# Core areas of 129 by 127 pixels turned like a pinwheel (137 pairs of blocks for 145), and the first 24 pairs transformed in stage one and kept

**Profiler page.** The page is one execution under the profiler, slowest core; times in us unless marked ns, Lnnn a source line. Parts: engine busy times, 40 slices in busy tenths (PEclk is TensorE's granted clock), DMA queues, the critical chain, the costliest instruction groups (busy, mean ns, idle before and its releaser), DMA issues.

```text
span 942.2 us, 10236 instructions; the slowest of 8 cores (939.0 to 942.2 us)
## 1 busy us (share of the span) xinstructions
PE 603.4 (64%) x3779; PEld 559.2 (59%) x3779; DVE 809.0 (86%) x873; ACT 403.9 (43%) x688; POOL 68.3 (7%) x83
## 2 busy tenths in 40 slices
PE   0000000000020199999999999999999999999996
PEld 0000000000010199898989999999999999999655
DVE  3877797779767837898899999999999999999894
ACT  0000000000010024454767877877778678677522
POOL 0000000000000000001023011020110120110101
PEclk9999999999999999999999999999999999999999
DMA  8999999999999512227399679699598887798817
GB/s 243 336 343 342 337 337 336 338 341 334 323 342 322 187 58 68 68 60 107 87 162 200 151 166 238 171 220 230 157 258 191 221 201 192 183 232 217 197 71 209
DMA packets 61493, 206.68 MB, mean 219 GB/s; under 512 B 27828, under 2 KB 29956, under 8 KB 41732
## 3 DMA queue, kind: packets, MB, share of 16 engines
q1 hardware_dynamic: 43348, 157.46, 50.5%
q0 software_dynamic: 18096, 48.57, 28.7%
HBM read 155.68 MB, written 25.17 MB: 192 GB/s over the span
## 4 chain that ended last, share of the span: by engine, by line
PE 51%; DMA 28%; DVE 15%; issue 4%; ACT 1%; SPq 1%; DVEq 0%; POOL 0%; ACTq 0%
DMA t_buf<-in_x_all 27%; PE ps L691 8%; PE ps L628 8%; PE ps L656 6%; PE ps L657 6%; PE ps L658 6%; DVE acc L1152 6%; DVE y L1064 5%; PE ps L746 3%; PE ps L723 2%; PE ps L724 2%; PE ps L725 2%; PE ps L726 2%; PE ps L727 2%; PE ps L641 2%
## 5 line engine op out<-in xcount | busy, mean ns | idle before, releaser
L1152 DVE SCALAR_TENSOR_TENSOR acc<-t_buf,taps,acc 128x2048 f32<-128x2048 f32 (+4 forms) x216 | 385.3, 1788 | 3.6
L1064 DVE BATCH_NORM_STATS2 y<-t_buf 128x6 f32<-128x512 f32 x384 | 236.6, 681 | 61.4 <-DMA t_buf<-in_x_all 61.1
L628 PE MATMUL ps<-dft_s,xt 128*128 128x128 f32 x870 | 124.2, 280 | 253.0 <-DMA xt<-in_x_px 253.0
L628 PEld LDWEIGHTS ps<-dft_s,xt 128*128 128x128 f32 x870 | 118.4, 195 | 259.2 <-DMA xt<-in_x_px 254.2
L784 ACT ACTIVATE bx_hi<-ps 128x384 fp32r<-128x384 f32 x145 | 71.9, 496 | 304.1 <-PE ps L628 300.4
L656 PE MATMUL ps<-wi_hi,bx_hi 128*128 128x384 f32 x435 | 159.4, 366 | 3.6 <-DVE tf L1117 2.3
L658 PE MATMUL ps<-wi_hi,bx_lo 128*128 128x384 f32 x435 | 147.1, 338 | 0.0
L657 PE MATMUL ps<-wi_lo,bx_hi 128*128 128x384 f32 x435 | 147.1, 338 | 0.0
L691 PE MATMUL ps<-dftt_s,tf 128*128 128x128 f32 (+1 forms) x816 | 106.6, 275 | 7.2 <-DVE tf L1117 7.2
L691 PEld LDWEIGHTS ps<-dftt_s,tf 128*128 128x128 f32 x816 | 103.0, 191 | 10.5 <-DVE tf L1117 10.4
L1117 DVE TENSOR_TENSOR tf<-ps,fil 128x384 f32<-128x384 f32 x145 | 79.9, 552 | 27.3 <-PE ps L658 25.6
(11 more groups left out here) (74 smaller groups left out, 600.5 us busy)
## 6 DMA issues: line engine op xcount, KB each, us to landing
t_buf<-in_x_all SPq DMA_DIRECT2D x94, 1024.0 KB, 16.4
xt<-in_x_px SPq DMA_DIRECT2D x72, 384.0 KB, 5.1
y<-in_x_own POOLq DMA_DIRECT2D x18, 1024.0 KB, 12.7
out<-y SPq DMA_DIRECT2D x18, 1024.0 KB, 8.5
tmp<-tmp POOLq DMA_DIRECT2D x12, 1024.0 KB, 9.1
acc<-tmp POOLq DMA_DIRECT2D x12, 1024.0 KB, 8.7
t_buf<-in_x_all SPq DMA_DIRECT2D x8, 256.0 KB, 14.7
y<-in_x_own POOLq DMA_DIRECT2D x3, 600.0 KB, 13.6
```

Of the source, the lines that this page charges most:

```text
L628: mm = nc.tensor.matmul(dft_bank(n)[:, k * P:(k + 1) * P], xt[:, u % XRING, q, k * P:(k + 1) * P], dft_s[:], start=(k == 0), stop=(k == KT ...
L1064: ins = nc.vector.bn_stats(bnst[:, at:at + 6], ring[:, n % RING, i * BN:(i + 1) * BN])
L1152: nc.vector.scalar_tensor_tensor(dst, src, weight, dst, ALU.mult, ALU.add).then_inc(tap[k], 1)
```

**Timings so far.**

- time, median of 3: 939.34 us
- the profiled execution's own time: 943.98 us
- its span, slowest core: 942.2 us (cores 939.0 to 942.2)
- TensorE (PE) busy: 603.4 us, 64%
- VectorE (DVE) busy: 809.0 us, 86%
- ScalarE (ACT) busy: 403.9 us, 43%
- chain that ended last: PE 51%, DMA 28% (27% of it the image's ring), DVE 15%
- moved by DMA: 206.68 MB

**Computes.**

```python
# x (2, 384, 256, 256), P = 8
t = einsum('bchw,oc->bohw', gn(x), w_in)           # gn: group norm, 32 groups of 12 channels, over the whole image
tf = rfft2(t in blocks of 8 x 8) * fft_filter      # a filter per channel
t = irfft2(tf)
t = conv_general_dilated(t, w_dw, (1, 1), 'SAME')  # depthwise 3 x 3
x1, x2 = t[:, :192], t[:, 192:]
g = gelu(x1, approximate=False) * x2
out = x + einsum('bchw,oc->bohw', g, w_out)
```

**Modification.** The four areas of an image are now 129 rows by 127 columns (and one more pixel), turned by quarter turns around the middle. Such an area has no column to its right, so the 17th pair of each strip goes, 8 pairs in all; the last window has two rows for one, and the block at the corner gives its right edge. Pairs 0 to 23 are loaded, transformed and split into leading and low part during stage one, and pairs 0 to 21 are kept in the space that `acc`, `g1_hi`, `g1_lo`, `g2` and `y` use later. The image is read in stage one without the pixels of these 24 pairs; their statistics are taken from the transformed blocks in PSUM (`kept_statistics`) and brought into the others by `kept_entry`, once for each third of the channels. The last third is aggregated in two steps, the first after 22 of its 31 chunks. The small inputs are loaded between the chunks. VectorE makes the low parts of pairs 27 to 35, before of pairs 3 to 37.

```diff
-STRIP_PAIRS = PARTS * NPAIR + 1
+STRIP_PAIRS = PARTS * NPAIR
 PAIRS = OWN * STRIP_PAIRS + 2 * NPAIR + 1
+LAST_ROWS = 2
+ROWS = SIDE + 1
 UNITS = -(-PAIRS // UNIT)
 AHEAD = 3
 BXRING = AHEAD + 2
 TFRING = 2 * NPAIR + 1
-LOW_BY_VECTOR = range(AHEAD, 2 * STRIP_PAIRS + NPAIR)
+STASH = 24
+KEPT = STASH - 2
+PRE = STASH + AHEAD
+LOW_BY_VECTOR = range(PRE, 2 * STRIP_PAIRS + NPAIR)
...
-NCHUNK = H * W // CHUNK
+LEFT = H * W - STASH * P
+HEAD = LEFT % CHUNK
+SIZES = [HEAD] + LEFT // CHUNK * [CHUNK]
+NCHUNK = len(SIZES)
 IN_PIECES = KT * NCHUNK - 2
 RING = 6
+SMALL_FROM, UNITS_FROM, SPLITS_AT = 2, 8, 8
+ENTRIES = 1 + LEFT // BN
+MERGED = 22
...
+def stash_unit_chunk(u):
+    return UNITS_FROM + 3 * u // 2
+def stash_pairs_at(n):
+    return [p for p in range(STASH) if stash_unit_chunk(p // UNIT) + 1 + p % UNIT == n]
...
-    return g % PARTS == PARTS - 1 or g == GROUPS_X - 1
+    return g == GROUPS_X - 1
...
+        with nc.sbuf_tensor("kept", [P, KEPT, 2, CH], F32R) as kept:
+            pass
         acc = sb("acc", [P, KT, SR, SIDE])
+        g1_hi = sb("g1_hi", [P, SR, SIDE], F32R)
+        g1_lo = sb("g1_lo", [P, SR, SIDE], F32R)
+        g2 = sb("g2", [P, SR, SIDE], F32R)
...
+        def hi_of(n):
+            return kept[:, n, 0] if n < KEPT else bx_hi[:, n % BXRING]
+        def lo_of(n):
+            return kept[:, n, 1] if n < KEPT else bx_lo[:, n % BXRING]
         def t_whole(S):
-            return USE["right", S] + 1
+            return (USE["t", S, PARTS - 1, KT - 1] if S < OWN else USE["right", S]) + 1
...
+                at = 2 * (n - SMALL_FROM)
+                for dst, src in small[max(at, 0):max(at + 2, 0)]:
+                    sp.dma_start(dst, src).then_inc(set_in, 16)
+                for u in range(STASH // UNIT):
+                    if n == stash_unit_chunk(u):
+                        load(u)
                 if n == KT * NCHUNK - EARLY:
-                    for u in range(2):
+                    for u in range(STASH // UNIT, STASH // UNIT + 2):
...
+                if n < STASH:
+                    pe.wait_ge(ac_done, n + 1)
+                nc.tensor.matmul(dft_bank(n), minus_one[:], hi_of(n), start=False, stop=True,
...
-                forward(n + AHEAD)
+                if n + AHEAD >= PRE:
+                    forward(n + AHEAD)
                 mix(n)
-                rest(n + AHEAD - 1)
+                if n + AHEAD - 1 >= PRE:
+                    rest(n + AHEAD - 1)
...
-            for n in range(AHEAD):
+            for n in range(PRE):
                 forward(n)
-                if n < AHEAD - 1:
-                    rest(n)
+                rest(n)
...
+                if n < STASH:
+                    first = dft_bank(n).rearrange("p (k a f) -> p k a f", k=KT, a=2)[:, :, :, 0]
+                    nc.scalar.activation(dcs[:, :, n], first, ACT.Identity)
+                if n - BXRING >= KEPT:
+                    act.wait_ge(a_done, n - BXRING + 1)
+                nc.scalar.activation(hi_of(n), dft_bank(n), ACT.Identity).then_inc(bx_ready, 1)
...
+            def kept_statistics(n):
+                dve.wait_ge(bx_ready, n + 1)
+                both = dft_bank(n).rearrange("p (k a f) -> p k a f", k=KT, a=2)
+                for k in range(KT):
+                    ins = nc.vector.bn_stats(ac_st[:, k, n * 6:(n + 1) * 6], both[:, k, :, 1:])
+                ins.then_inc(ac_done, 1)
+            made = [0]
+            def few_link(ins):
+                made[0] += 1
+                ins.then_inc(few_made, 1)
+                dve.wait_ge(few_made, made[0])
+            def kept_entry(k):
+                dve.wait_ge(ac_done, STASH)
+                few_link(nc.vector.bn_aggr(few_mv[:, 0:2], ac_st[:, k]))
+                few_link(nc.vector.bn_stats(few_st, dcs[:, k].rearrange("p n a -> p (n a)")))
+                few_link(nc.vector.bn_aggr(few_mv[:, 2:4], few_st))
+                few_link(nc.vector.tensor_tensor(few[10], few[0], few[0], ALU.mult))
+                few_link(nc.vector.tensor_tensor(few[11], few[10], few[1], ALU.add))
+                few_link(nc.vector.tensor_scalar(few[12], few[3], float(STASH), None, ALU.mult))
+                few_link(nc.vector.tensor_scalar(few[13], few[11], STASH * (P - 2) / 2, None, ALU.mult))
+                for half in range(2):
+                    at = 3 * half
+                    few_link(nc.vector.memset(bnst[:, at:at + 1], STASH * P / 2))
+                    few_link(nc.vector.tensor_scalar(bnst[:, at + 1:at + 2], few[2], 1 / EDGE, None, ALU.mult))
+                    few_link(nc.vector.tensor_tensor(bnst[:, at + 2:at + 3], few[12], few[13], ALU.add))
...
+                for pair in stash_pairs_at(n):
+                    kept_statistics(pair)
+                if k == KT - 1 and c == MERGED - 1:
+                    dve.wait_ge(chunk_used, n + 1)
+                    nc.vector.bn_aggr(mv[:, k], bnst[:, 0:(last + 1) * 6]).then_inc(merged, 1)
+                    dve.wait_ge(merged, 1)
+                    seen = STASH * P + sum(SIZES[:MERGED])
+                    for half in range(2):
+                        at = 3 * half
+                        nc.vector.memset(aggregated[:, at:at + 1], seen / 2).then_inc(merged, 1)
+                        nc.vector.tensor_copy(aggregated[:, at + 1:at + 2], mv[:, k, 0:1]).then_inc(merged, 1)
+                        nc.vector.tensor_scalar(aggregated[:, at + 2:at + 3], mv[:, k, 1:2], seen / 2, None,
+                                                ALU.mult).then_inc(merged, 1)
                 if c == NCHUNK - 1:
+                    if k == 0:
+                        kept_entry(0)
                     dve.wait_ge(chunk_used, n + 1)
-                    nc.vector.bn_aggr(mv[:, k], bnst).then_inc(stat_ready, 1)
+                    if k == KT - 1:
+                        dve.wait_ge(merged, 7)
+                    nc.vector.bn_aggr(mv[:, k], aggregated if k == KT - 1 else bnst).then_inc(stat_ready, 1)
...
+            mine = np.rot90(x[b], c, axes=(1, 2))
+            taps = np.rot90(w_dw[order][:, 0], c, axes=(1, 2))
+            filt = fft[order]
+            outside = np.ones((H, W), bool)
+            for q in range(STASH):
+                S, at = divmod(q, STRIP_PAIRS)
+                outside[S * SR:(S + 1) * SR, at * EDGE:(at + 1) * EDGE] = False
+            left = mine[inner][:, outside].reshape(KT, P, LEFT)
             n = SIDE // EDGE + 1
```

More of the change, by code:

```diff
@@ L92, in part_of @@
 def part_of(n):
-    S, q = n // STRIP_PAIRS, n % STRIP_PAIRS
-    p = min(q // NPAIR, (1 if S == OWN else PARTS - 1))
-    return S * PARTS + p, q - p * NPAIR
+    g = min(n // NPAIR, GROUPS_X - 1)
+    return g, n - g * NPAIR
 FIRST_COLS = 3 * PC // 2
@@ L312, in conv_kernel @@
         gst = sb("gst", [P, 12])
-        gmean_s = tmp[:, 0].rearrange("p a b -> p (a b)")[:, 0:P]
+        tmp0 = tmp[:, 0].rearrange("p a b -> p (a b)")
+        gmean_s = tmp0[:, 0:P]
+        sel_s = tmp0[0:40, P:2 * P]
+        filt_s = tmp0[0:40, 2 * P:2 * P + CH]
+        diag_s = tmp0[:, 2 * P + CH:3 * P + CH]
+        wo_raw = tmp0[:, 3 * P + CH:3 * P + 3 * CH].rearrange("p (k c) -> p k c", k=2)
         wi = tmp[:, 1].rearrange("p a b -> p (a b)")[:, 0:KT * CH].rearrange("p (k c) -> p k c", k=KT)
         ring = t_buf[:].rearrange("p a k r c -> p (a k r c)")[:, 0:RING * CHUNK].rearrange("p (n c) -> p n c", n=RING)
[L318 to L324, removed]
+        y2 = y[:, 2].rearrange("p a b -> p (a b)")
+        bnst = y2[:, 512:512 + ENTRIES * 6]
+        ac_st = y2[:, 1280:1280 + KT * STASH * 6].rearrange("p (k c) -> p k c", k=KT)
+        dcs = y2[:, 1728:1728 + KT * STASH * 2].rearrange("p (k n a) -> p k n a", k=KT, a=2)
+        few = [y2[:, 1888 + n:1889 + n] for n in range(16)]
+        few_mv, few_st = y2[:, 1888:1892], y2[:, 1892:1898]
+        acc_free, g_free, y_free = 8, 16, KEPT
         ps = ctx.enter_context(nc.psum_tensor("ps", [P, 8, 512], F32))
@@ L329, in conv_kernel @@
         chunk_in = [sem(f"chunk_in{r}") for r in range(RING)]
+        few_made = sem("few_made")
+        ac_done = sem("ac_done")
+        merged = sem("merged")
         piece_in = [[sem(f"piece_in{n}_{i}") for i in range(CHUNK // BN)] for n in range(KT * NCHUNK - IN_PIECES)]
@@ L447, in t_bank @@
             cols = PC if S < OWN else 2 * PC
-            rows = SR if S < OWN else 1
+            rows = SR if S < OWN else LAST_ROWS
             return bank(USE["t", S, p, k])[:, 0:rows * cols].rearrange("p (r c) -> p r c", c=cols)
@@ L454, in _ @@
         def _(sp):
[L455 to L463, removed]
+            small = ((dft_s[:], dft), (diag_s, diag), (sel_s, select), (filt_s, filt),
+                     (wo_raw[:, 0], w_out[0:P]),
+                     (wo_raw[0:LO, 1], w_out[P:HID2]),
+                     (wo_raw[P - LO:P, 1], w_out[P:HID2]),
+                     (dftt_s[:], dft_t),
+                     (taps[:], w_dw.rearrange("(k p) o -> p k o", p=P)),
+                     (gmean_s, group_mean),
```

(98 more changed lines are left out.)

46 lines of the change are left out of this document (16 added, 30 removed).

**Estimate beforehand.** Transfers bound stage one; in stage two TensorE works back to back, the bound passing to VectorE in later strips. 939.3 - 2 (last aggregation) - 18 (first two strips) - 11 (later strips) + 3 (tail) = 911 us, range 902 to 921.

**After the run.** Faster: a run takes 1.2% less time than it did.

The changed kernel takes 928.17 us (median of 4 runs: 926.69, 927.17, 929.18 and 988.61), the kernel before 939.50 us beside it: a ratio of 0.9877, 95% interval 0.9863 to 0.989. That is 11.3 us faster, where 28 were forecast. On a second chip the two kernels took 930.21 and 943.47 us, a ratio of 0.9861 (0.9846 to 0.9875), 13.3 us.

A forecast was written before the change was run, and what follows sets the result against it.

The forecast's parts named there:

- the six later strips: Stage two: 1.8 us less per strip, 11 us in all, not 16, as the bound passes from TensorE to VectorE.
- inside 59 us of slack: Stage one: VectorE's new instructions, some 12 us net, fit into its 59 us of slack while transfers stay the bound.
- the way to end slower: Stage one: VectorE waits 3.5 us per kept pair, 84 us, overrunning slack by 37 us: about 948 us; slower: 0.04.
- The 2 us for the shorter last aggregation: End of stage one: last aggregation reads 222 numbers for 768, some 2.5 of 3.62 us go, counted as 2 us.
- The first two strips: Stage two: 18 us less, as TensorE loses 24 forward transforms and two pairs, VectorE 24 low parts and two filterings.
- The tail: After the last filtering: plus 3 us, since the last window has two rows for one, with longer instructions.

**Why the prediction was wrong.**

The prediction said 911 us; 928.17 were measured. The direction was right, and so was most of stage two; one step failed outright, and one term was too large. On the second chip, where each kernel has a trace near its timed median, stage one accounts for 11.7 us of the miss of 15 and the six later strips for 3.6.

The main cause: stage one grew by 5.6 and 9.7 us (first filtering, mean of eight cores, in the pair of traces of each chip) where 2 us less were forecast. The step that failed put all new work of stage one "inside 59 us of slack": I added the durations of VectorE's new instructions (12 us), set them against its idle time, and took the transfers to go on at the old rate. The durations were right (up to the start of the last aggregation VectorE was busy 258.2 us, for 246.2 before), but the time is set by the order. VectorE's statistics of a kept pair wait for TensorE and ScalarE, and TensorE's next transform stands in its program behind a low part that waits for those very statistics. This ring turns once in 3.40 us, and VectorE waits up to 2.71 us in it while the next chunk of the image is there. It takes 4.6 us a chunk, where the transfers that go with one need 3.8. For 60 us the six buffers hide that. Then the DMA engines fall from 340 to 210 GB/s (110 to 127 us), and to 201 once more (140 to 151 us), when VectorE, with every buffer full, stops for 9.7 us to bring the kept pairs into the statistics and to aggregate a third. Shown by a run: with TensorE making the transform of pair n + 1 ahead of the low part of pair n, and ScalarE taking them in that order, the same work took 922.01 us where the changed kernel took 930.21 beside it, and stage one ended 9.1 us earlier; the same stop of 9.7 us then left the transfers at 324 GB/s. The prediction had named this round as the way to end slower, at 3.5 us a pair, but summed it as all or nothing against the slack: 24 rounds for 84 us of new waiting. It gives no such overrun, since image statistics are done inside the rounds; what it costs is the 79 us the stretch took less the 65 us its transfers needed, of which the buffers hide a part. The 2 us for the shorter last aggregation were right: it fell from 3.62 to 1.16 us, and with the new areas alone, no pair kept, the first filtering came 1.8 us earlier than before.

The Trainium skill, "Trainium Architecture — The Big Picture", section "Inside one NeuronCore", states that each engine has its own instruction stream, and that engines synchronize only through semaphores. The trace of the changed kernel agrees: the transform at 51.28 us waits, by the program, for no step of VectorE, and started only when the low part before it in TensorE's stream had been let through at 50.83.

The first two strips: forecast 18 us, measured 18.9 on the slowest core, 18.6 and 18.7 in the means of the two chips. The transforms of 24 pairs and two whole pairs left TensorE, the low parts left VectorE, and both counted. In part the sum came out right because two misses met: with the areas alone these strips took 118.2 us (mean of eight cores), with the pairs kept as well 105.7. That is 12.5 us for the kept pairs, where 13.9 of TensorE's time were computed from a transform of 0.58 us; and 6.2 us for the two pairs that are gone, where 5.3 were. TensorE, read as full in these strips from one stretch of 28 us, was busy 60.5 of 66 us from 386 to 452 us.

The six later strips: forecast 1.8 us each, 11 in all, measured 7.7. From one strip's fourth filtering to the next one's, the kernel before took 65.4, 67.0, 66.6, 66.7 and 66.6 us, the changed one 65.1, 66.4, 64.9, 64.9 and 65.1, and the last of the six gave 1.7. The last four gave 1.5 to 1.8, as forecast: in the chain of waits from 587 to 653 us every step was TensorE's before, and most of them are VectorE's now, which is busy 64.89 of 66 us and has little left to give. The first two gave 0.9 together. I had read one strip's row, in which TensorE was full, and multiplied by six. From 455 to 521 us, across most of the first of them, TensorE was busy only 61.9 of 66 us in the kernel before, and the chain ran already through VectorE (L1152 is its part of the 3 x 3 convolution):

```profile
by line: DVE acc L1152 43.5%; issue 28.7%; DVE tf L1117 7.6%; DVE g L1201 4.9%; PE ps L691 4.5%; DVE acc L1167 3.5%; PE ps L628 3.0%; PE ps L656 2.4%; PE ps L657 2.4%; PE ps L658 2.4%; PE ps L641 0.5%; DVEq L1116 0.0%
```

So a pair less on TensorE freed almost nothing there. The second strip takes 66.6 to 67.2 us on the cores of the kernel before, and with the new areas either about 64.9 us or 66.4 and more: all eight cores of the first trace of the changed kernel took the longer time, three cores of its second trace the shorter, and two with no pair kept. What decides between them is open.

The tail: forecast 3 us more, measured 3.0 (3.7 in the means of the second chip). It went with the second row of the last window; no run has that row alone.

The net of the two parts: with the areas of 129 by 127 alone, no pair kept, the kernel took 930.12 us, the same as with both parts. All of the measured gain is that of the areas; the kept pairs took from stage one (11.5 us) about what they gave to stage two (12.5 us). With the order turned they bring 8.1 us.

**What to carry to other kernels.**

Idle time of an engine is not room for work that waits on others: follow one item round all engines, set its round trip times the items against the time that the transfers of the same stretch need, and see what stands behind it in each program. Buffers hide such a lag only until they are full; after that every further stop reaches the transfers. Where engines work through fixed lists, issue the next item's first step ahead of this item's step that waits. A bound read from one stretch holds for that stretch; before a saving is multiplied by the strips, read the busy row of each, and what its chain of waits runs through.

**What the runs showed of the hardware.**

The granted clock in the rows and TensorE's pace did not go together in stage one. In the changed kernel the rows say 1.00 there, and yet the six matmuls of a transform took 1.48 us, where they take 0.83 in a later strip. The timeline of TensorE in stage one of the changed kernel:

```profile
61.48 1.48 PE L680 MATMUL ps<-dft_s,xt 128*128 128x128 f32 x6
```

With the order turned the rows of core 4 show 0.50 from 85 us on, for the same 1.48 us; there TensorE had had one transform of 0.83 us at 66.35 us, after two back to back, and was idle for 3.8 us behind it (the granted clock from 66 to 75 us is 0.66, from 75 to 85 us 0.50). So a 1.00 ahead of TensorE's first dense work is no proof of the 2.4 GHz level; the durations have to be read. The mean granted clock of that kernel is 0.84 to 0.87 on the cores of its other executions as well. With the order turned this cost nothing that shows, since VectorE waited there for the image and not for TensorE. In the closed ring the slow transform is a part of each round; whether the ring would have held VectorE up with transforms of 0.83 us is shown by no run. The Trainium skill, "TensorE: Matmul & The Clock Gate", section "What's actually happening", has 1.2 GHz as the default of an array that has not been busy; the durations agree, the 1.00 in the rows does not.
